# Six chunks in place of eight in the edge sort of a two-layer GNN kernel

## The chip, the cores and the metric

The kernel runs on one core of one Trainium2 chip. The metric is the device time of one execution in microseconds; lower is better. A core has TensorE (PE; its weight loads are listed apart as PEld), VectorE (DVE), ScalarE (ACT), GpSimd (POOL) and SyncE (SP), which follow queues of instructions of their own and meet at semaphores. DMAs are issued by SP, ACT and POOL.

## The reference

There are 12,500 nodes with 64 features and 200,000 edges, with `dst` sorted and `src` in any order. The first layer sums the edges' 64 attributes by source node, the second is an attention over the edges of each destination. Cut to what matters:

```
h = relu(layernorm(x))
aggr = segment_sum(edge_attr_64, src, 12500)          # by source: src isn't sorted
x = x + relu(concat(h, aggr) @ W1 + b1) @ W2 + b2
h = relu(layernorm(x))
z = h @ W_fc.T
a = leaky(z[src] @ w0 + z[dst] @ w3 + e2 terms + terms of the 2nd and 3rd moments of z[src], z[dst])
w = softmax of a over the edges of each dst
x = x + segment_sum(w * (z[src] + e2 @ W_edge.T @ W_e2n.T), dst, 12500)
```

## The kernel before

**Two halves.** The first half forms `aggr`; it is a sort of the edges by block of source node, with sums behind it. The second half gathers `z[src]` by indirect DMA and runs the attention. Dense layers lie between them. The change touches the first half alone.

**The sort.** The edges are cut into NM = 196 macros of 1024 (8 columns of 128; the last one has 320 edges). The nodes form NB = 98 blocks of 128. For each macro DVE writes block one-hots (`rank_onehots`, L1310), PE turns them into ranks (L979, L982), DVE picks them by a product (`rank`, L1328), ACT sums them into row numbers (`rank_out`, L725, then L728 writes the indices `idx`, and L733 in `row_sources` writes a column of the edge rows), and POOL scatters the edge rows into a scratch table in DRAM, eight indirect DMAs a macro, one for each column (`scatter`, L633). Buffers of edge rows and indices are four macros deep.

**Chunks.** `MS` lists how many macros each chunk has. Within a chunk the edges are sorted by block, each block padded to whole tiles of 128 rows. Before a chunk starts its edges are counted by block (`count_onehots`, also L1310, with `count` on PE, L948); `COUNTS` spreads these over the macros of the chunk before, for the second chunk over macros 3 to 5. Then `bases(c)` on DVE turns the counts into first rows (a chain of small operations with the scan L1353 over 784 columns). When a chunk's scatters are done, its table is read back in groups of `GRP` = 4 tiles: an SP load (`load_group`, L490), on DVE the distances to the block's first node (`sources_from`, L1407), two one-hot operations (L1413), on PE four matmuls (L1014), and on DVE four adds into the accumulator `work` (`add`, L1400). `tables(c)` makes the tables that tell each tile its block. A chunk of M macros is given GN = (NB + 8M)/4 groups, rounded up, whatever the data. `GROUPS` spreads chunk c-1's groups over the macros of chunk c, from its third on.

**The tail.** The last chunk has no chunk behind it. Its GN[7] = 57 groups are summed after the loop over the macros, when the last scatters have landed: SP loads (L522), DVE distances (`tail_sources`, L1559) and half the one-hots (`tail_onehots`, L1567), ACT the other half (L779, L783), PE a clearing matmul and four with two places each (`tail_group`, L1025, L1032), and DVE one add of four blocks (`tail_add`, L1581). The dense layers start when all are added.

**Scratch tables.** There are three, taken in turn as `BUF` says; `TILES` gives each the tiles of its largest chunk. They are zeroed before first use by four DMAs each from ACT's queue (`zero_fill`, L685): table 0 at the start, table 1 at macros 1, 3, 5 and 7, table 2 at macros 12, 16, 20 and 24 (`FILLS`).

**Other work in the loop.** Each macro's destinations are counted as well, with signs from ACT (`destination_signs`, L741, L743) and matmuls (L991), spread by `DSTS` from macro 8 to two before the last chunk. From macro 13 on every second macro carries `pair_work`, four small DVE operations of a normalization. At macro 4 DVE normalizes all nodes (L1492, L1494).

The order on each engine is that of the code, macro by macro: in the DVE program a macro has its rank product, the next macro's one-hots, then its groups and counts in turn. The lines that fix the sizes are these:

```
GN = [-(-(NB + G * MS[c]) // GRP) for c in range(NCH)]
BUF = (0, 1, 2, 1, 2, 1, 2, 1)
TILES = [max(GN[c] * GRP for c in range(NCH) if BUF[c] == b) for b in range(3)]
    GROUPS.update(share(list(range(G0[c - 1], G0[c])), A0[c] + LAG, A0[c + 1]))
    COUNTS.update(share(list(range(A0[c], A0[c + 1])), A0[c - 1] + (3 if c == 1 else LAG), A0[c] - LAG))
```

Of the kernel before, what the change touches and what calls it, by code (L numbers as in the profile page):

```python
# [42 lines left out]
SLOPE = 0.01  # L43
OFF = -1e30
FLOOR = -1e20
MS = (8, 20, 34, 38, 34, 26, 20, 16)
NCH = len(MS)
A0 = [sum(MS[:c]) for c in range(NCH + 1)]
GRP, LAG = 4, 2
GN = [-(-(NB + G * MS[c]) // GRP) for c in range(NCH)]  # L50
G0 = [sum(GN[:c]) for c in range(NCH + 1)]
# [8 lines left out]
ASIDE = GRP * AW  # L60
FIRST = MS[0] + 1
DST_FROM, DST_TO = 8, A0[NCH - 1] - 2
# [18 lines left out]
FILLS = {m: (b, (k,)) for b, first, gap in ((1, 1, 2), (2, A0[1] + 4, 4)) for k in range(4) for m in (first + k * gap,)}  # L81
CHUNK = [c for c in range(NCH) for _ in range(MS[c])]
assert sum(MS) == NM and max(GN) * GRP <= SMAX
assert (NB + GRP) * AW <= (NB + 1) * TW and NM % U == 0 and 0 < LR < P and LG + 1 < G and NB % CH == 0 and 0 < REST < NB
# [1873 lines left out]
```

How the kernel before makes its waits and increments, by code:

```python
    def __call__(self, ins):  # L93
        self.k += 1
        ins.then_inc(self.sem, 1)
        self.eng.wait_ge(self.sem, self.base + self.k)
# [339 lines left out]
        @block.sync  # L436
# [4 lines left out]
            def load_ea(s, m):  # L441
                rows = e64[bass.ds(m * ME, ME), :] if not isinstance(m, int) else e64[m * ME:(m + 1) * ME, :]
                sp.dma_start(ea_sb[:, s, :, 0:D], rows.rearrange("(p g) c -> p g c", g=G)).then_inc(s_ea[s], 16)
            def load_e2(it):
                sp.dma_start(e2_sb[:, bass.ds(it * (2 * G), 2 * G), :].rearrange("p (m g) c -> p m (g c)", g=G),
                             e2[bass.ds(it * (2 * ME), 2 * ME), :].rearrange("(m p g) c -> p m (g c)", p=P, g=G)
                             ).then_inc(s_e2, 16)
            sp.wait_ge(s_src, 16 * 8)
            for m in range(4):
                load_ea(m, m)
            with nc.allow_non_contiguous_dma(reason="small transposed weights"):
# [6 lines left out]
            sp.dma_start(b2_sb[:, :], b2.rearrange("(a d) -> a d", a=1).to_broadcast([P, D])).then_inc(s_w, 16)  # L461
            sp.dma_start(wfc_sb[:, :], W_fc).then_inc(s_w, 16)
            sp.dma_start(wedge_sb[:, :], W_edge).then_inc(s_w, 16)
            sp.dma_start(wm_sb[:, 0, :], W_m1).then_inc(s_w, 16)
            sp.dma_start(wm_sb[:, 1, :], W_m2).then_inc(s_w, 16)
            sp.wait_ge(s_zfill[0], 64)
            sp.wait_ge(s_xpad, 1)
            for p0, p1 in LANES:
# [56 lines left out]
            sp.wait_ge(s_tst, 144)
            sp.wait_ge(s_one, 1)
            for c in range(NB // CZ):
```

## Time and profile before

| | before |
|---|---|
| median of 3 runs | 4250.11 us (4249.18 to 4251.44) |
| profiled execution, its own time | 4251.76 us |
| its span, first to last instruction | 4249.9 us |
| busy: PE, DVE, ACT, POOL | 2236.7, 3025.6, 2174.1, 3008.9 us |
| scatters of the sort (L633) | 1563, busy 1516.2 us |
| gathers of the second half (L661) | 1563, busy 1485.1 us |
| last scatter issued at | 2032.10 us |
| last add of the tail (L1581) at | 2116.91 us |

The profile is of one execution. Times in rows of a timeline are microseconds from the start of the span; a row gives start, duration, engine, line, operation, output<-inputs, and in brackets the engine's idle time before it and what ended that. "issue" is idle time that no semaphore explains. A granted clock of 0.50 is the lower and 1.00 the upper of TensorE's two levels (1.2 and 2.4 GHz). Durations that ran side by side overlap, so busy times don't add up to the span.

### The profile page before, as it was taken

How to read it: one execution, taken by the hardware profiler on the slowest of the kernel's cores; microseconds unless marked ns; L12 is line 12 of the kernel's file. 1: busy time of each engine (PE TensorE's matmuls, PEld its weight loads, DVE VectorE, ACT ScalarE, POOL GpSimd, SP SyncE). 2: the span in 40 equal slices, each digit the busy share in tenths (PEclk: the TensorE clock that was granted, in tenths of full speed). 3: DMA queues.
4: the chain of work that ended last, by engine and by line, in shares of the span. 5: the costliest groups of instructions: out<-in, count | busy, mean ns of one | idle time of the engine just before them, and what ended most of it. 6: DMA issues, size and time to landing. Idle time of an engine off the chain costs nothing.

```text
span 4249.9 us, 58472 instructions
## 1 busy us (share of the span) xinstructions
PE 2236.7 (53%) x12290; PEld 1811.9 (43%) x12291; DVE 3025.6 (71%) x9203; ACT 2174.1 (51%) x9095; POOL 3008.9 (71%) x3151
## 2 busy tenths in 40 slices
PE   4566666766787787879785333232232332332332
PEld 1344544555666576768665222222222222222221
DVE  8775556666677777888666877777777777777776
ACT  2768777786877786732652433333333333333332
POOL 5777777777777777777107777777777777777773
PEclk6565655565555655655897555555555555555555
DMA  8553333333444444545311222222222222222222
GB/s 232 160 148 100 89 84 78 92 86 86 93 100 93 97 105 97 112 100 115 79 34 29 38 36 36 36 36 36 36 36 36 36 36 36 35 36 36 35 36 80
DMA packets 726919, 308.40 MB, mean 73 GB/s; under 512 B 661869, under 2 KB 662029, under 8 KB 726480
## 3 DMA queue, kind: packets, MB, share of 16 engines
q1 hardware_dynamic: 612608, 160.26, 19.1%
q0 software_dynamic: 100032, 105.80, 12.0%
q10 hardware_dynamic: 13968, 39.17, 2.6%
q14 instruction: 235, 1.93, 0.2%
q8 instruction: 76, 1.25, 0.1%
HBM read 206.21 MB, written 98.73 MB: 72 GB/s over the span
## 4 chain that ended last, share of the span: by engine, by line
POOL 48%; issue 19%; PE 11%; ACT 7%; DVE 7%; DMA 6%; DVEq 1%; SPq 1%; POOLq 0%; ACTq 0%
POOL zg L661 32%; POOL sorted_dram L633 16%; PE half_banks L1014 4%; DMA z_sb<-sorted_dram 3%; ACT z_sb L725 2%; ACT ohp L741 2%; ACT ohj L743 2%; DMA sorted_dram<-ea_sb,idx 2%; DVE work L1400 2%; PE half_banks L1032 1%; PE half_banks L1181 1%; DVE oh_all L1310 1%; DVEq L1389 1%; ACT half_banks L860 1%; PE half_banks L1116 1%
## 5 line engine op out<-in xcount | busy, mean ns | idle before, releaser
L633 POOL DMA_INDIRECT sorted_dram<-ea_sb,idx x1563 | 1516.2, 970 | 501.8 <-issue 460.8
L661 POOL DMA_INDIRECT zg<-z_dram,idx x1563 | 1485.1, 950 | 524.3 <-issue 524.3
L1014 PE MATMUL half_banks<-z_sb,zg 128*128 128x65 f32 x4280 | 919.3, 393 | 415.7 <-DVE work L1400 380.5
L1014 PEld LDWEIGHTS half_banks<-z_sb,zg 128*128 128x128 f32 x4280 | 882.1, 305 | 573.9 <-DVE zg L1413 532.3
L860 ACT ACTIVATE half_banks<-half_banks,f_s 128x80 f32<-128x80 f32 x1568 | 358.5, 316 | 896.6 <-DVE half_banks L1786 896.6
L1195 PE MATMUL low_banks<-ident,f_max 80*128 80x80 f32 x196 | 77.5, 395 | 1126.1 <-DVE f_max L1842 1126.1
L741 ACT ACTIVATE ohp<-trow,zg 128x128 bf16<-128x128 f32 x1568 | 477.2, 386 | 270.2 <-PE low_banks L991 262.5
L725 ACT ACTIVATE z_sb<-z_sb 128x98 f32<-128x98 f32 x1560 | 417.5, 269 | 316.8 <-DVE z_sb L1328 316.7
L1201 PE MATMUL low_banks<-zg,work 128*80 128x68 f32 x3136 | 470.8, 345 | 198.3 <-ACT work L875 198.3
L1195 PEld LDWEIGHTS low_banks<-ident,f_max 80*128 80x128 f32 x196 | 35.6, 182 | 1192.7 <-DVE f_max L1842 1192.7
L1400 DVE TENSOR_TENSOR work<-work,half_banks 128x65 f32 x2140 | 462.4, 216 | 106.2 <-DVE work L1400 58.0
L1201 PEld LDWEIGHTS low_banks<-zg,work 128*80 128x80 f32 x3136 | 432.8, 250 | 240.1 <-ACT work L875 240.1
L1413 DVE TENSOR_TENSOR zg<-half_banks,away 128x256 f32<-128x256 f32 x1070 | 445.3, 418 | 1.6 <-issue 0.7
L743 ACT ACTIVATE ohj<-trow,zg 128x98 bf16<-128x98 f32 x1568 | 436.7, 361 | 0.0
L1310 DVE TENSOR_TENSOR oh_all<-half_banks,sj_all 128x784 bf16<-128x784 f32 x392 | 377.1, 965 | 1.2 <-PE low_banks L948 0.5
L1407 DVE TENSOR_TENSOR away<-z_sb 128x4 f32<-128x4 f32 x535 | 85.2, 159 | 389.6 <-DMA z_sb<-sorted_dram 388.9
L725 ACT ACTIVATION_READ_ACCUMULATOR z_sb<-z_sb 128x1 f32 x1560 | 290.8, 186 | 0.0
L1816 DVE SCALAR_TENSOR_TENSOR work<-half_banks,work 128x640 f32<-128x640 f32 x196 | 161.7, 825 | 165.3 <-ACT work L864 165.3
L1819 DVE TENSOR_REDUCE f_top<-work 128x80 f32<-128x640 f32 x196 | 240.2, 1226 | 6.7
L868 ACT ACTIVATE f_fact<-f_ratio 80x2 f32<-80x2 f32 x196 | 39.9, 203 | 374.6 <-DVE f_ratio L1797 374.6
L1776 DVE TENSOR_SCALAR idx<-src_i 128x8 int32 (+1 forms) x196 | 35.2, 180 | 245.2 <-DMA zg<-z_dram,idx 208.9
L1328 DVE TENSOR_TENSOR z_sb<-low_banks,oh_all 128x784 f32<-128x784 f32 x196 | 189.6, 967 | 19.2 <-PE low_banks L982 17.6
(315 smaller groups left out, 3553.8 us busy)
## 6 DMA issues: line engine op xcount, KB each, us to landing
z_sb<-sorted_dram SPq DMA_DIRECT2D x592, 132.0 KB
ea_sb<-in_edge_attr_dram SPq DMA_DIRECT2D x195, 256.0 KB
sorted_dram<-ea_sb,idx POOLq DMA_INDIRECT x1563
zg<-z_dram,idx POOLq DMA_INDIRECT x1563
sorted_dram<-big_b ACTq DMA_DIRECT2D x4, 3333.0 KB, 14.4
sorted_dram<-big_b ACTq DMA_DIRECT2D x4, 3069.0 KB, 12.7
f_t<-t_dram SPq DMA_DIRECT2D x196, 40.0 KB, 2.9
sorted_dram<-big_b ACTq DMA_DIRECT2D x4, 1353.0 KB, 11.1
```

The lines of the kernel that those rows point to most:

```text
L633: g_.indirect_dma_start(out=sorted_dram[BUF[c]][:, :], out_offset=bass.IndirectOffsetOnAxis(ap=idx[0:n, m % 4, g:g + 1], axis=0), in_=ea_s ...
L661: g_.indirect_dma_start(out=zg[0:n, s, g, 0:ZW + 1], out_offset=None, in_=z_dram[:, :], in_offset=bass.IndirectOffsetOnAxis(ap=idx[0:n, s, ...
L725: ins = a_.activation(at, at, ACT.Copy, accum_out=pos_f[:, m % 4, g:g + 1])
L741: a_.activation(ohp[:, s, g, :], iota_h[:, :], ACT.Sign, bias=dst_p[:, d * G + g:d * G + g + 1], scale=-1.0)
L743: ins = a_.activation(ohj[:, s, g * NB:(g + 1) * NB], iota_h[:, 0:NB], ACT.Sign, bias=dst_j[:, d * G + g:d * G + g + 1], scale=-1.0)
L860: ins = a_.activation(f_masks[:, q % 2, g, :], f_masks[:, q % 2, g, :], ACT.Identity, bias=f_s[:, q % 2, g:g + 1])
L1014: ins = t_.matmul(banks[4 + n % 3][:, u * AW:(u + 1) * AW], oh_step[:, n % 3, u, :], es_sb[:, n % 4, u, 0:AW], start=True, stop=True)
L1201: ins = t_.matmul(banks[2 + q % 2][0:W, 0:RW], f_probs[:, q % 2, g, :], zg[:, q % SL, g, :], start=(g == 0), stop=(g == G - 1))
L1310: return v_.tensor_tensor(out.rearrange("p (g j) -> p g j", g=G), iota_ps[:, 0:NB].unsqueeze(1).to_broadcast([P, G, NB]), values[:, cols_o ...
L1400: v_.tensor_tensor(row, row, banks[4 + n % 3][:, u * AW:(u + 1) * AW].unsqueeze(1), ALU.add).then_inc(s_add, 1)
L1413: ins = v_.tensor_tensor(oh_step[:, n % 3, 2 * h:2 * h + 2, :], iota_ps.unsqueeze(1).to_broadcast([P, 2, P]), away[:, n % 3, 2 * h:2 * h + ...
L1819: v_.tensor_reduce(f_top[:, :], scores.rearrange("p g n -> p n g"), X_AXIS, ALU.max).then_inc(f_gmax, 1)
```

## The change

One line changes. The number of macros stays 196, and so do their order, the scatters and the gathers; everything that is computed from `MS` follows.

```
-MS = (8, 20, 34, 38, 34, 26, 20, 16)
+MS = (8, 22, 46, 50, 44, 26)
```

The chunks now start at macros 0, 8, 30, 76, 126 and 170 in place of 0, 8, 28, 62, 100, 134, 160 and 180. The scratch tables get 164, 500 and 468 tiles in place of 164, 404 and 372.

On SP, the queue's end: the loads of the last two macros' groups (L490), the short loads of the last macro, then the tail's loads (L522). Before:

```order
L482 DMA ea_sb<-in_edge_attr_dram 64x64
L490 DMA z_sb<-sorted_dram 128x4x66 x5
L502 DMA e_sb<-in_edge_attr_dram 128x16
L506 DMA e_sb<-in_edge_attr_dram 128x4
L506 DMA e_sb<-in_edge_attr_dram 64x2 x2
L506 DMA e_sb<-in_edge_attr_dram 128x10
L490 DMA z_sb<-sorted_dram 128x4x66 x5
L522 DMA z_sb<-sorted_dram 128x4x66 x57
```

and now:

```order
L482 DMA ea_sb<-in_edge_attr_dram 64x64
L490 DMA z_sb<-sorted_dram 128x4x66 x5
L502 DMA e_sb<-in_edge_attr_dram 128x16
L506 DMA e_sb<-in_edge_attr_dram 128x4
L506 DMA e_sb<-in_edge_attr_dram 64x2 x2
L506 DMA e_sb<-in_edge_attr_dram 128x10
L490 DMA z_sb<-sorted_dram 128x4x66 x5
L522 DMA z_sb<-sorted_dram 128x4x66 x77
```

Nothing moves there but the count of the tail's loads, 57 before and 77 now.

On SP, from macro 179's groups to macro 182's; before, a chunk ended with macro 179 (L443 loads the next macro's edge rows, L447 two macros' short attributes, L490 a group). Before:

```order
L490 DMA z_sb<-sorted_dram 128x4x66 x5
L443 DMA ea_sb<-in_edge_attr_dram 128x8x64 x2
L447 DMA e_sb<-in_edge_attr_dram 128x2x16
L443 DMA ea_sb<-in_edge_attr_dram 128x8x64
L490 DMA z_sb<-sorted_dram 128x4x66 x4
```

and now:

```order
L490 DMA z_sb<-sorted_dram 128x4x66 x5
L443 DMA ea_sb<-in_edge_attr_dram 128x8x64
L490 DMA z_sb<-sorted_dram 128x4x66 x5
L443 DMA ea_sb<-in_edge_attr_dram 128x8x64
L447 DMA e_sb<-in_edge_attr_dram 128x2x16
L490 DMA z_sb<-sorted_dram 128x4x66 x5
L443 DMA ea_sb<-in_edge_attr_dram 128x8x64
L490 DMA z_sb<-sorted_dram 128x4x66 x4
```

The two macros without groups at the switch are gone; groups now go on at 4 or 5 a macro.

On DVE, macro 3, with the counts of the second chunk (L1310 with a count; L1328 is macro 4's rank product). Before and now as one piece of the difference:

```order
 L1267 TENSOR_TENSOR zg<-zg,oh_all 128x1568
 L1268 SCALAR_TENSOR_TENSOR zg<-oh_all,zg 128x1568
-L1310 TENSOR_TENSOR oh_all<-half_banks,sj_all 128x784 x6
+L1310 TENSOR_TENSOR oh_all<-half_banks,sj_all 128x784 x7
 L1328 TENSOR_TENSOR z_sb<-low_banks,oh_all 128x784
 L1310 TENSOR_TENSOR oh_all<-half_banks,sj_all 128x784
```

One more counting one-hot stands ahead of macro 4's product. At macro 4 their number stays 7, at macro 5 it goes from 7 to 8.

## Rows read from the trace of the kernel before

**Rows 1.** The page's groups: line, engine, operation, count | busy, mean ns | idle before.
```profile
L633 POOL DMA_INDIRECT sorted_dram<-ea_sb,idx x1563 | 1516.2, 970 | 501.8 <-issue 460.8
L661 POOL DMA_INDIRECT zg<-z_dram,idx x1563 | 1485.1, 950 | 524.3 <-issue 524.3
```

**Rows 2.** Waits of POOL from 130 to 2035 us: total, times, longest.
```profile
POOL sorted_dram L633 <- issue: 443.1, 1453, 0.3
POOL sorted_dram L633 <- ACT ea_sb L733: 14.3, 47, 0.3
```

**Rows 3.** Stretches: length, busy (count) of PE, PEld, DVE, ACT, POOL; clock, DMA, GB/s.
```profile
400.00:600.00 200.00, 123.35 (x630) 95.16 (x629) 115.66 (x384) 161.27 (x759) 151.68 (x159) 0.62 0.37 91
1600.00:1800.00 200.00, 161.25 (x890) 136.31 (x889) 165.98 (x632) 148.46 (x709) 151.86 (x158) 0.64 0.47 104
```

**Rows 4.** Timeline of POOL and DVE at two of the scans L1353.
```profile
312.60 1.36 POOL L633 DMA_INDIRECT sorted_dram<-ea_sb,idx  x1 [0.30 <-issue]
...
1038.57 1.79 DVE L1353 TENSOR_TENSOR_SCAN z_sb<-ones_f,z_sb 128x784 f32<-128x784 f32 x1
...
1038.85 2.27 POOL L633 DMA_INDIRECT sorted_dram<-ea_sb,idx  x1 [0.30 <-issue]
```

**Rows 5.** Timeline at the start: DVE's seven counts of macro 4, POOL's first scatter of macro 5.
```profile
91.82 6.68 DVE L1310 TENSOR_TENSOR oh_all<-half_banks,sj_all 128x784 bf16<-128x784 f32 x7
...
102.77 0.96 POOL L633 DMA_INDIRECT sorted_dram<-ea_sb,idx  x1 [5.17 <-ACT ea_sb L733]
```

**Rows 6.** Timeline in the last chunk: products L1328, distances L1407, indices L728, a scatter.
```profile
1953.08 0.97 DVE L1328 TENSOR_TENSOR z_sb<-low_banks,oh_all 128x784 f32<-128x784 f32 x1
...
1964.55 0.97 DVE L1328 TENSOR_TENSOR z_sb<-low_banks,oh_all 128x784 f32<-128x784 f32 x1
...
1983.92 0.96 DVE L1328 TENSOR_TENSOR z_sb<-low_banks,oh_all 128x784 f32<-128x784 f32 x1
...
1987.19 0.21 ACT L728 ACTIVATE idx<-pos_f 128x8 int32<-128x8 f32 x1
1987.60 0.16 DVE L1407 TENSOR_TENSOR away<-z_sb 128x4 f32<-128x4 f32 x1
...
1994.25 0.96 DVE L1328 TENSOR_TENSOR z_sb<-low_banks,oh_all 128x784 f32<-128x784 f32 x1
...
1999.28 0.96 POOL L633 DMA_INDIRECT sorted_dram<-ea_sb,idx  x1 [0.30 <-issue]
...
2003.20 0.96 DVE L1328 TENSOR_TENSOR z_sb<-low_banks,oh_all 128x784 f32<-128x784 f32 x1
```

**Rows 7.** Timeline at the loop's end: the tables on DVE, the last scatter, first distances.
```profile
2028.59 0.33 DVE L1371 TENSOR_SCALAR z_sb<-z_sb,lane 128x228 f32<-128x228 f32 x1
...
2032.10 0.92 POOL L633 DMA_INDIRECT sorted_dram<-ea_sb,idx  x1 [0.30 <-issue]
...
2034.03 0.27 DVE L1591 TENSOR_SCALAR z_sb<-z_sb 1x228 int32<-1x228 f32 x1
...
2036.54 0.16 DVE L1559 TENSOR_TENSOR away<-z_sb 128x4 f32<-128x4 f32 x1 [2.24 <-DMA z_sb<-sorted_dram]
```

**Rows 8.** The tail: its first, seventh and last add; then the stretch as in rows 3.
```profile
2040.22 0.43 DVE L1581 TENSOR_TENSOR work<-work,half_banks 128x260 f32 x1 [1.60 <-PE half_banks L1032]
...
2047.88 0.43 DVE L1581 TENSOR_TENSOR work<-work,half_banks 128x260 f32 x1 [0.23 <-PE half_banks L1032]
...
2116.91 0.43 DVE L1581 TENSOR_TENSOR work<-work,half_banks 128x260 f32 x1 [1.00 <-PE half_banks L1032]
...
2042.00:2117.00 75.00, 66.28 (x494) 58.08 (x492) 49.87 (x162) 63.31 (x159) 0.00 (x0) 1.00 0.44 88
```

**Rows 9.** A zero fill (KB, us to landing); indices and first scatter of macro 18.
```profile
sorted_dram<-big_b ACTq DMA_DIRECT2D x4, 3069.0 KB, 12.7
...
231.95 0.21 ACT L728 ACTIVATE idx<-pos_f 128x8 int32<-128x8 f32 x1
...
235.58 0.95 POOL L633 DMA_INDIRECT sorted_dram<-ea_sb,idx  x1 [0.30 <-issue]
```

## The prediction

> **What bounds the kernel now.** I read the page's groups first, then who waits, then stretches of the sort, then its end. The page shows two streams of 1563 indirect transfers on GpSimd (POOL): the scatter of the sort (L633) and the gather of the second half (L661) [rows 1]. Only the sort is cut into chunks. In the sort, from 130 us to 2035 us, POOL's idle time is 443.1 us of "issue", in pieces of 0.3 us, and waits put down to ACT only 14.3 us, none over 0.3 us, which is the usual gap again [rows 2]. So one scatter follows another every 0.96 + 0.30 = 1.26 us, a macro of eight takes 10.1 us, and the pace doesn't depend on the rest: POOL is busy 151.7 us of 200 (159 scatters) where DVE is busy 115.7 us, and 151.9 us (158) where DVE is busy 166.0 us [rows 3]. While the scatters run, work on DVE, PE and ACT is covered. When the last one has been issued (2032.10 us, [rows 7]) the last chunk's groups are still to be summed: POOL has nothing to do, and the tail runs on DVE, ACT and PE from 2036.54 us to 2117 us [rows 7, 8]. Everything after waits for that. The chunk plan therefore has a covered part and a part in the open.
>
> **The count of groups.** A chunk of M macros needs (98 + 8M)/4 groups of four tiles, rounded up. Before: 41, 65, 93, 101, 93, 77, 65, 57 = 592, of which 535 are summed in the loop and 57 in the tail. After: 41, 69, 117, 125, 113, 77 = 542, of which 465 are in the loop and 77 in the tail. So the loop loses 70 groups and the tail gains 20.
>
> **Term 1, the 70 groups gone from the loop: 0.** In the loop five groups and a macro's other work take DVE 10.33 us, four groups with some more other work 8.95 us [rows 6], so a group costs it some 1.8 us, and 70 of them about 125 us. All lies beside scatters that keep 1.26 us whether DVE is loaded or not [rows 3], so it is worth nothing while the indices come in time. That cover is what term 5 looks at.
>
> **Term 2, 20 more groups in the tail: +27.6 us.** There is one add L1581 for each tail group; the first starts at 2040.22 us, the seventh at 2047.88 and the 57th at 2116.91 [rows 8]: from the seventh on 69.03 us for 50 groups, 1.38 us each. The six intervals ahead of it are shorter, 7.66/6 = 1.28 us. Added groups come at the steady end: 20 x 1.38 = 27.6 us. PE does the work of a group in four matmul pairs and a clearing matmul, ACT and DVE are not far behind (63.3 and 49.9 of 75 us busy, PE 66.3), and the granted clock is 1.00, the upper level of 2.4 GHz, for all of 2042 to 2117 us [rows 8]. Nothing is left to hide it: POOL is at 0. Bounds: 20 x 1.28 = 25.6 us, and by the whole tail, its start included, 20 x (2116.91 - 2036.54)/57 = 28.2 us.
>
> **Term 3, two chunk switches fewer: -1.9 us.** A switch isn't a stop for POOL, except at one instruction. At 1038.85 us a scatter takes 2.27 us in place of 0.96, while DVE runs the scan L1353 (1.79 us) [rows 4]. Six chunks, from the third on, have their scan in this stretch; the scatter beside it takes 1.36 us at the first of the six [rows 4], all lie between 1.36 and 2.28 us, and together they are 5.8 us over six of 0.96, so 1.0 us each. Two of the six scans go. The Trainium skill ("GPSIMD Engine Reference", section 8, Key points) says that GpSimd shares its SBUF interfaces with VectorE and loses to instructions with two SBUF inputs; the scan is one, and with its whole 1.79 us the term would be -3.6 us. By the rows I take -1.9, from -0.8 to -2.6.
>
> **Term 4, the start: +0.9 us.** The counts of the second chunk are made at macros 3, 4 and 5, before: 6, 7, 7, now: 7, 7, 8. At 102.77 us POOL has sat idle for 5.17 us and waits for the indices of macro 5, and DVE works without a gap ahead of them: six one-hots, the normalization, seven more one-hots in 6.68 us from 91.82 us on, and then the product L1328 from which ACT makes the indices [rows 5]. One more one-hot ahead of it is 6.68/7 = 0.95 us. The second added one comes at macro 5, behind that point; whether macro 6 waits for it I leave to the bounds, 0 (a wait elsewhere covers it) to 1.9.
>
> **Term 5, the tail's start: +0.5 us.** Three things move it. (a) DVE must keep up in the last chunk. There the loop now has 113 groups for 24 macros (4.71), before 65 for 14 (4.64). From one product L1328 to the next, a macro with 5 groups took 10.33 us (1983.92 to 1994.25), one with 4 groups and a pair's normalization 8.95 us (1994.25 to 2003.20) [rows 6]. Every other macro has that normalization, some 0.5 us, so 5 groups come to 10.6 us on average and 4 to 8.7: 17 x 10.6 + 7 x 8.7 = 241 us against 24 x 10.1 = 242 us of scatters. It just fits, and the indices written at 1987.40 us are first used at 1999.28, 11.9 us later [rows 6]. (b) The tables of the last chunk have 308 columns in place of 228. Their chain on DVE and PE runs from 2028.59 to 2034.30 us, 5.7 us [rows 7]; wholly scaled by 308/228 it is 2.0 us longer, and since part of each operation doesn't grow I take +1.4 us. Cover: DVE was done at 2034.30 us and then waited 2.24 us for the first tiles [rows 7]. (c) Through terms 3 and 4 the last scatter comes 1 us earlier, which eats more of that cover. Sum -0.5 to +1; slower macros do occur, 11.47 us for five groups from 1953.08 us on [rows 6]. I take +0.5, from -0.5 to +4.
>
> **Term 6, larger zero fills: 0.** Two of the three scratch buffers grow from 404 and 372 to 500 and 468 tiles, so a quarter of the second, the unit of a fill, goes from 3069 to 3861 KB. It takes 12.7 us to land [rows 9], after in proportion 16.0. They go out on ACT's queue, ahead of its index work, and fill the DMA engines; a scatter that lands late delays the groups and the index buffer. The thinnest margin is at macro 18: indices at 232.16 us, first scatter at 235.58 [rows 9], 3.4 us, about what a fill grows. I take 0, up to +3.
>
> Sum: 27.6 - 1.9 + 0.9 + 0.5 + 0 = +27.1 us. The profiled execution took 4251.76 us (span 4249.9), so 4278.9 on it; the median of the three runs is 4250.11, 1.65 us less, and on that the forecast is **4277 us** (+0.64%). All the gain asked of fewer groups falls where POOL covers it, and the loss where nothing does.
>
> **Rivals.**
> 1. DVE falls behind in the last chunk. If its 5-group macros run between 10.33 and 11.47 us, at 10.9, the 24 macros take 17 x 10.9 + 7 x 8.95 = 248 us, 5.6 us more than the scatters. POOL doesn't stop (11.9 us in hand), but the tail starts late by 5.6 less the 1 us of cover left: 4277 + 4.6 = 4282. For it: the row of 11.47. Against it: 241 us is the sum of the usual macros, and after twelve macros at 4.6 groups 11.9 us were still in hand [rows 6]. Chance 8%.
> 2. PE's clock. If the longer tail doesn't keep the upper level, its matmuls run at 1.2 GHz. PE is busy for 66.28 us over 54 groups, 1.2 us each [rows 8]; twice that for 20 groups is at most +24 us: 4301. Against it: PE was busy for 66.3 us of 75 and the upper level held to the end of the tail [rows 8]; the added groups are the same work for longer. Chance 3%.
> 3. Not slower. The scatters could be slowed by DVE's group work, only evenly, so that I can't see it; 70 groups fewer would then make POOL faster. It decides from 27.1/70 = 0.39 us per group: above that the kernel is faster, and at 0.39 it gives 4250. Only L1407 (0.16 us) has both inputs in SBUF like the scan; if its whole time were lost on POOL the gain would be 70 x 0.16 = 11 us, so 4266. (That is the case by the rule of the Trainium skill's page of term 3; the rows bear it out for the long scan alone.) Against it: 159 and 158 scatters in 200 us with DVE at 115.7 and 166.0 us busy [rows 3]; that leaves no 1% for it. Chance 4%: 1 for more than the full price (faster), 2 for the full price (the same), 1 for the 4266.
> 4. The larger fills stall POOL early at several macros, 3 to 4 us: 4281. Chance 5%.
>
> **How the numbers follow.** The forecast's case has 78%; 2% is for something unseen, split between faster and the same. Its own range is 25.6 - 2.6 + 0 - 0.5 = +22.5 to 28.2 - 0.8 + 1.9 + 4 + 3 = +36.3 with every bound at its end; ends don't come together, and I take +21 to +34 with the run's own 1 to 2 us: 4271 to 4284, which also takes in rivals 1 and 4. What a measurement here can tell from no change is about 0.2%, 8.5 us: slower starts at 4258.6 us. Only rival 3 at its price, or something unseen, gives less: slower 95%, the same 3%, faster 2%.
>
> **What would show it.** Right: POOL's last scatter ends within 2 us of 2033 us; L1581 has 77 adds at 1.38 us; the tail ends 26 to 28 us later, and all behind it is shifted by as much and unchanged; DVE's busy time falls by some 100 us (70 groups of 1.8 us less, 20 tail groups of 1 us more) without any gain. Term 3: four scatters beside L1353 that are longer than 1.3 us after the one of the second chunk, not six. Term 5: the wait of the first L1559 for its DMA shrinks to 0 to 2 us. Wrong: scatters before 2033 us that wait over 1 us for ACT's L733 (rival 4), an interval in which POOL's count per 200 us rises over 159 (rival 3), or a granted clock under 1.0 in the tail (rival 2).

## The result, and the profile after

The changed kernel takes 4276.81 us in the median against 4249.95 us before, a ratio of 1.0061 (95% interval 1.0048 to 1.0075): 26.9 us slower. Its median is over four executions, one of which took 4641.24 us and is set aside in the ratio; the median of the other three is 4276.30 us. The forecast was 4277.0 us, from 4271 to 4284. A later comparison gave +32.2 us, and it shows which term of the sum was thin; it stands among the experiments as e_after2. The profiled execution took 4277.32 us, its span is 4275.5 us.

First the page's groups of the kernel after (line, engine, operation, count | busy, mean ns | idle before); they answer to [rows 1]:

```profile
L633 POOL DMA_INDIRECT sorted_dram<-ea_sb,idx x1563 | 1514.7, 969 | 502.7 <-issue 461.7
L661 POOL DMA_INDIRECT zg<-z_dram,idx x1563 | 1485.1, 950 | 524.1 <-issue 524.1
...
L1407 DVE TENSOR_TENSOR away<-z_sb 128x4 f32<-128x4 f32 x465 | 74.1, 159 | 542.9 <-DMA z_sb<-sorted_dram 542.4
```

Both streams of POOL are what they were, to 1.5 us of busy time in 1516 and none in 1485. There are 465 groups in the loop in place of 535. DVE's busy time fell by 94 us (3025.6 to 2931.8) and PE's by 65 us, and the kernel became slower: the work that went was not what anyone waited for. It turned into waits; DVE's idle time before L1407 went from 389.6 to 542.9 us.

The stretches of after (busy and count of PE, PEld, DVE, ACT, POOL; granted clock, DMA share, GB/s), as in [rows 3] and, from 2042 us on, [rows 8]:

```profile
400.00:600.00 200.00, 111.45 (x584) 82.98 (x582) 103.37 (x320) 166.27 (x776) 151.81 (x159) 0.61 0.35 87
1600.00:1800.00 200.00, 143.17 (x686) 115.47 (x687) 134.41 (x493) 124.00 (x622) 152.13 (x158) 0.56 0.39 90
1830.00:2030.00 200.00, 192.06 (x812) 171.81 (x811) 170.66 (x731) 48.66 (x342) 151.74 (x159) 0.50 0.52 112
2042.00:2144.00 102.00, 90.16 (x669) 79.05 (x668) 67.79 (x220) 87.39 (x219) 0.00 (x0) 1.00 0.46 92
```

POOL issues 158 or 159 scatters in 200 us, as before, with DVE 12 to 32 us less busy in the first two stretches. In the third, the dense last chunk, the pace holds too. The tail keeps the upper clock (1.00, 2.4 GHz) for its 102 us.

The end of the loop and the tail in the timeline of after, answering to [rows 7] and [rows 8]:

```profile
2029.59 0.43 DVE L1371 TENSOR_SCALAR z_sb<-z_sb,lane 128x308 f32<-128x308 f32 x1
...
2031.47 0.92 POOL L633 DMA_INDIRECT sorted_dram<-ea_sb,idx  x1 [0.31 <-issue]
...
2036.03 0.31 DVE L1591 TENSOR_SCALAR z_sb<-z_sb 1x308 int32<-1x308 f32 x1
2036.27 0.14 DVE L1559 TENSOR_TENSOR away<-z_sb 128x4 f32<-128x4 f32 x1
...
2039.93 0.43 DVE L1581 TENSOR_TENSOR work<-work,half_banks 128x260 f32 x1 [2.00 <-PE half_banks L1032]
...
2047.34 0.43 DVE L1581 TENSOR_TENSOR work<-work,half_banks 128x260 f32 x1 [0.23 <-PE half_banks L1032]
...
2143.99 0.42 DVE L1581 TENSOR_TENSOR work<-work,half_banks 128x260 f32 x1 [1.05 <-PE half_banks L1032]
```

The last scatter is issued 0.63 us earlier and the first add starts 0.29 us earlier. Then 77 adds stand in place of 57, and the last starts 27.08 us later. From there to the end it is 2131.49 us, before 2133.00. So the profiled difference of 25.57 us is -0.63 at the last scatter, +0.34 to the first add, +27.37 in the tail and -1.51 behind it. The bracket that is missing at the first L1559 matters too: before, DVE waited 2.24 us there for the first tiles [rows 7]; now its tables come last.

### The profile page after: what moved, and what is told of

The parts are those of the page before. It is cut to its first block, busy times and chain, and to the rows that moved or that the text cites. A ratio compares the mean times of both kernels' runs of the same rounds, so it can differ in the third digit from the quotient of the medians.

```text
span 4275.5 us, 56914 instructions
## 1 busy us (share of the span) xinstructions
PE 2171.5 (51%) x11890; PEld 1737.4 (41%) x11891; DVE 2931.8 (69%) x8737; ACT 2196.7 (51%) x9155; POOL 3007.5 (70%) x3151
## 3 DMA queue, kind: packets, MB, share of 16 engines
q1 hardware_dynamic: 586208, 153.50, 18.2%
q0 software_dynamic: 100032, 105.80, 11.8%
## 4 chain that ended last, share of the span: by engine, by line
POOL 48%; issue 19%; PE 12%; DVE 7%; ACT 7%; DMA 5%; DVEq 1%; SPq 1%; POOLq 0%; ACTq 0%
POOL zg L661 32%; POOL sorted_dram L633 16%; PE half_banks L1014 5%; DMA z_sb<-sorted_dram 3%; DMA sorted_dram<-ea_sb,idx 2%; ACT ohp L741 2%; ACT z_sb L725 2%; ACT ohj L743 2%; PE half_banks L1032 2%; DVE work L1400 1%; PE half_banks L1181 1%; DVE oh_all L1310 1%; PE low_banks L948 1%; DVEq L1389 1%; ACT half_banks L860 1%
## 5 line engine op out<-in xcount | busy, mean ns | idle before, releaser
L1014 PE MATMUL half_banks<-z_sb,zg 128*128 128x65 f32 x3720 | 826.6, 404 | 523.8 <-DVE work L1400 489.7
L1014 PEld LDWEIGHTS half_banks<-z_sb,zg 128*128 128x128 f32 x3720 | 787.6, 313 | 682.3 <-DVE zg L1413 653.3
L741 ACT ACTIVATE ohp<-trow,zg 128x128 bf16<-128x128 f32 x1568 | 477.2, 387 | 241.0 <-PE low_banks L991 232.2
L1400 DVE TENSOR_TENSOR work<-work,half_banks 128x65 f32 x1860 | 401.6, 216 | 85.4 <-DVE work L1400 47.2
L1407 DVE TENSOR_TENSOR away<-z_sb 128x4 f32<-128x4 f32 x465 | 74.1, 159 | 542.9 <-DMA z_sb<-sorted_dram 542.4
L743 ACT ACTIVATE ohj<-trow,zg 128x98 bf16<-128x98 f32 x1568 | 436.8, 361 | 0.0
L1413 DVE TENSOR_TENSOR zg<-half_banks,away 128x256 f32<-128x256 f32 x930 | 387.2, 418 | 1.5 <-issue 0.7
L1310 DVE TENSOR_TENSOR oh_all<-half_banks,sj_all 128x784 bf16<-128x784 f32 x392 | 376.3, 966 | 1.4 <-PE low_banks L948 0.5
L1328 DVE TENSOR_TENSOR z_sb<-low_banks,oh_all 128x784 f32<-128x784 f32 x196 | 189.6, 967 | 14.1 <-PE low_banks L982 12.6
## 6 DMA issues: line engine op xcount, KB each, us to landing
sorted_dram<-big_b ACTq DMA_DIRECT2D x4, 3861.0 KB, 16.1
```

The costliest lines, as they stand in the source:

```text
L741: a_.activation(ohp[:, s, g, :], iota_h[:, :], ACT.Sign, bias=dst_p[:, d * G + g:d * G + g + 1], scale=-1.0)
L743: ins = a_.activation(ohj[:, s, g * NB:(g + 1) * NB], iota_h[:, 0:NB], ACT.Sign, bias=dst_j[:, d * G + g:d * G + g + 1], scale=-1.0)
L1014: ins = t_.matmul(banks[4 + n % 3][:, u * AW:(u + 1) * AW], oh_step[:, n % 3, u, :], es_sb[:, n % 4, u, 0:AW], start=True, stop=True)
L1310: return v_.tensor_tensor(out.rearrange("p (g j) -> p g j", g=G), iota_ps[:, 0:NB].unsqueeze(1).to_broadcast([P, G, NB]), values[:, cols_o ...
L1400: v_.tensor_tensor(row, row, banks[4 + n % 3][:, u * AW:(u + 1) * AW].unsqueeze(1), ALU.add).then_inc(s_add, 1)
L1413: ins = v_.tensor_tensor(oh_step[:, n % 3, 2 * h:2 * h + 2, :], iota_ps.unsqueeze(1).to_broadcast([P, 2, P]), away[:, n % 3, 2 * h:2 * h + ...
```

## The experiments

They ran on three chips, where the kernel before had medians of 4249.94 us (chip 11: e_tail77, e_tail97, e_pad70, e_scan4), 4254.95 us (chip 14: e_first20, e_first32, e_steep, e_tail55) and 4250.53 us (chip 12: e_big_tables, e_keep57, e_tail53, e_after2). Times are given against those. Moments and waits are compared with the one trace of the kernel before, which is from none of these three groups of runs; each kernel's trace is of a single execution. The rival theories were that the loss comes with large chunks, large tables or fewer switches, and not with the tail's count; and that groups in the loop are not free.

### The tail alone, at two lengths

```
-MS = (8, 20, 34, 38, 34, 26, 20, 16)
+MS = (8, 20, 34, 38, 34, 36, 26)        # e_tail77
+MS = (8, 20, 34, 38, 34, 26, 36)        # e_tail97
```

> Seven chunks 8, 20, 34, 38, 34, 36, 26: the tail has the 77 groups of the changed kernel, while the first five chunks stay as before, the largest table stays 404 tiles and the zero fills don't grow. The loop sums 490 groups (45 fewer). Theory (the loss is the tail's 20 groups at 1.38 us): +27.6 for them, -1.0 for one scan fewer beside a scatter, so +26 to +27 us against the kernel before, 77 adds L1581 at 1.38 us, first-to-last about 104 us. Rival (the loss comes from larger chunks, fills or tables, or from fewer switches, and not from the tail's count): well under +20 us. Rival (each loop group slows the scatters by 0.39 us, hidden by something else in the changed kernel): 45 fewer give -17, so +10 us.

> Seven chunks 8, 20, 34, 38, 34, 26, 36: the tail has 97 groups, 40 more than before; the loop sums 470. Theory: the tail is in the open and linear, 40 x 1.38 = +55.2, -1.0 for one scan fewer, +54 us. Rival (the first added groups are dear or cheap and the next are not, or the tensor engine's clock falls in a longer tail): off that line, with the lower clock for the last 20 groups up to +24 us more, +78 us. Rival (a last chunk with only 2.3 groups a macro leaves the vector engine more time, so the tail starts earlier): up to 2 us less, +52 us.

Measured: 4272.16 us, +22.2 (1.0055, 1.0039 to 1.0070), and 4302.09 us, +52.2 (1.0123, 1.0107 to 1.0138). The last add of e_tail97, the 97th, in its timeline, and the tail's stretch (its clock is 0.99 because the lower level lasts until 2044.3 us; from there to the last add it is the upper):

```profile
2040.32 0.43 DVE L1581 TENSOR_TENSOR work<-work,half_banks 128x260 f32 x1 [1.66 <-PE half_banks L1032]
...
2172.72 0.43 DVE L1581 TENSOR_TENSOR work<-work,half_banks 128x260 f32 x1 [0.98 <-PE half_banks L1032]
...
2042.00:2173.00 131.00, 115.71 (x856) 101.97 (x854) 87.00 (x282) 111.38 (x280) 0.00 (x0) 0.99 0.47 93
```

The tail is close to a straight line. From first to last add:

| kernel | tail groups | first to last add |
|---|---|---|
| e_tail53 | 53 | 71.50 us |
| e_tail55 | 55 | 74.41 us |
| before | 57 | 76.69 us |
| after | 77 | 104.06 us |
| e_tail77 | 77 | 104.72 us |
| e_tail97 | 97 | 132.40 us |

(132.40 - 71.50)/44 = 1.38 us a group, the price of the sum. Tables and fills of the size of before gave it in e_tail77 as in the changed kernel, so the tail's count is the cause. In total e_tail77 missed the expected 26 to 27 us and e_tail97 the 54: the last add came 25.87 and 55.81 us later than before, but from it to the end the two took 2126.37 and 2127.12 us in place of 2133.00. This is taken up at the end.

### 70 groups more in the loop

```
-GN = [-(-(NB + G * MS[c]) // GRP) for c in range(NCH)]
+GN = [-(-(NB + G * MS[c]) // GRP) + (0, 35, 20, 15, 0, 0, 0, 0)[c] for c in range(NCH)]
```

> The kernel before with 35, 20 and 15 empty groups more in the second, third and fourth chunk (tiles that hold no edges; they are loaded, made one-hot, multiplied and added like the others): 70 groups more in the loop, the tail stays 57. Theory (loop groups are covered by the scatters): 0, within 0.5 us of the kernel before, while the vector engine's busy time rises by about 125 us. The tables grow to 464 and 452 tiles, with the fills, which may cost up to 1 us. Rival (loop groups slow the scatters by 0.39 us each): +27 us. Rival (only the distances L1407 do, 0.16 us each): +11 us.

Measured: 4246.92 us, -3.0 (0.9993, 0.9984 to 1.0002). DVE's busy time is 3131.2 us, 105.6 more. The stretch from 400 to 600 us of e_pad70:

```profile
400.00:600.00 200.00, 162.75 (x826) 133.23 (x826) 148.09 (x539) 163.24 (x770) 151.81 (x159) 0.56 0.45 107
```

DVE 148.09 us busy in place of 115.66 [rows 3], and the same 159 scatters. The last scatter is issued 1.25 us later than before; 0.95 of it lies at the scans and 0.52 in one wait behind a fill, so nothing is left for the 70 groups, where 0.39 us each would be 27. The total of -3.0 us lies outside the 0.5 us that were expected. It isn't a gain of the sort: the last add comes 2.43 us later than before (1.25 of it at the last scatter), and the stretch behind it is 6.24 us shorter in the profiled execution. Term 1 is 0, and rival 3 is out.

### The cover has an edge

```
+MS = (8, 20, 38, 40, 38, 36, 16)        # e_steep
```

> Chunks 8, 20, 38, 40, 38, 36, 16: the tail is 57 groups as before and one switch fewer, but the 97 groups of the chunk of 36 must be summed beside 14 macros, 6.9 a macro in place of 4.64. Theory (a loop group costs the vector engine about 1.85 us, covered only up to some 4.7 groups a macro): a macro takes 10.6 + 1.93 x 1.85 = 14.2 us, 14 of them 198 us against 141 us of scatters, +57 less 10 to 12 us that the vector engine is ahead: +45 to +50 us, with waits of the scatters for ACT's indices or, behind the loop, a first L1559 that no longer waits for its DMA. Rival (loop groups are free at any density, another engine carries them): -1 us, the scan fewer.

Measured: 4305.24 us, +50.3 (1.0120, 1.0105 to 1.0136). In its last chunk, two products of DVE and POOL's first scatters of two macros:

```profile
1994.24 0.97 DVE L1328 TENSOR_TENSOR z_sb<-low_banks,oh_all 128x784 f32<-128x784 f32 x1
...
2008.47 0.97 DVE L1328 TENSOR_TENSOR z_sb<-low_banks,oh_all 128x784 f32<-128x784 f32 x1
...
1998.60 0.96 POOL L633 DMA_INDIRECT sorted_dram<-ea_sb,idx  x1 [4.27 <-ACT ea_sb L733]
...
2012.82 0.96 POOL L633 DMA_INDIRECT sorted_dram<-ea_sb,idx  x1 [4.41 <-ACT ea_sb L733]
```

A macro takes 14.23 us here, as worked out (14.2), and POOL waits 4.3 to 5.0 us at each from macro 187 to 194. In the mean, groups in the loop are free only as long as DVE finishes a macro within the 10.1 us of its scatters.

### The counts at the start

```
+MS = (8, 20, 48, 50, 44, 26)            # e_first20: the changed kernel, second chunk as before
+MS = (8, 32, 30, 38, 30, 22, 20, 16)    # e_first32: the kernel before, second chunk of 32
```

> The changed kernel with chunks 8, 20, 48, 50, 44, 26: the second chunk has 20 macros again, the tail (77) and the number of switches are those of the changed kernel. Theory (one more counting one-hot ahead of macro 4's product holds up macro 5's first scatter by up to 0.95 us): that scatter at about 102.1 us, 0.9 us earlier than in the changed kernel (103.01), where five kernels with 20 macros there had it between 101.9 and 102.8; in all +25 to +27 us against the kernel before. Rival (the start is covered by another wait): the same 103.0 us. Rival for the whole loss (the second chunk of 22 causes it): near 0.

> The kernel before with chunks 8, 32, 30, 38, 30, 22, 20, 16: the tail 57, all groups 592 and seven switches as before; the counts at macros 3, 4, 5 are 10, 11, 11 in place of 6, 7, 7. Theory (the start is bound by the vector engine): macro 5's first scatter 4 x 0.95 = 3.8 us later, about 106 us; the four more one-hots at macro 4 delay macro 6 by up to 3.8 more; +4 to +8 us in all. Rival (the counts are covered by an earlier wait, on the loads or the fill): within 1 us. Cost by count alone, all 12 added one-hots in the open: +11.5 us.

Measured: 4283.50 us, +28.6 (1.0067, 1.0051 to 1.0082), and 4266.38 us, +11.4 (1.0026, 1.0016 to 1.0035). The start of e_first32, macro 3's product and macro 5's first scatter:

```profile
58.02 0.96 DVE L1328 TENSOR_TENSOR z_sb<-low_banks,oh_all 128x784 f32<-128x784 f32 x1
...
109.75 0.95 POOL L633 DMA_INDIRECT sorted_dram<-ea_sb,idx  x1 [11.49 <-ACT ea_sb L733]
```

and of the kernel after:

```profile
57.82 0.96 DVE L1328 TENSOR_TENSOR z_sb<-low_banks,oh_all 128x784 f32<-128x784 f32 x1
...
103.01 0.96 POOL L633 DMA_INDIRECT sorted_dram<-ea_sb,idx  x1 [5.19 <-ACT ea_sb L733]
```

From the one to the other it is 51.73 us with eight more one-hots ahead (four at macro 3, four at macro 4), 45.19 us after with one more, and 44.15, 44.15 and 44.13 us in the kernel before, e_tail77 and e_first20, which have none: (51.73 - 44.15)/8 = 0.95 us each, and +1.04 for the one. So the counts are in the open. I had expected 106 us in e_first32 because I had left out macro 4's counts; all of the 12 stand in the open but for a part of the last four (the first scatter of macro 8 comes 8.9 us later). The total of +11.4 us is above the +4 to +8 of the theory and on the +11.5 by count alone; the 2.5 us beyond macro 8's 8.9 aren't located. That e_first20's scatter came at 102.95 us and not at 102.1 is no evidence against it: all its rows start 1 us later than the changed kernel's, macro 3's product at 58.82 us; in the kernel before it is at 58.62 us. Moments ahead of the counts move by 1 us between executions, and in the changed kernel this ate the microsecond.

e_first20 was to be at +25 to +27 us, a little faster than the changed kernel, and isn't. Its trace has a wait of 4.22 us for ACT's indices at macro 22, in the shadow of a fill of 3993 KB. That led to the next.

### The zero fills alone

```
-TILES = [max(GN[c] * GRP for c in range(NCH) if BUF[c] == b) for b in range(3)]
+TILES = [164, 500, 468]                 # e_big_tables
```

> The kernel before with the scratch tables of the changed kernel (164, 500, 468 tiles in place of 164, 404, 372), so that only the zero fills grow, from 3333 and 3069 to 4125 and 3861 KB a quarter. Theory: the fills of table 2 hold back a load of a group for 10 to 13 us, the vector engine waits and hands its macro's indices on late; the scatters have 3 us in hand there before, so +0 to +2 us, at macros 17 to 27. Rival (the fills cost at several macros, as in the kernel with 484 tiles, where one macro was 3.9 us late): +3 to +5 us. Rival (no cost at all): 0, with no wait of a scatter over 0.3 us after macro 10.

> The changed kernel itself beside these three on their chip, so that its parts can be subtracted: +26 to +28 us against the kernel before. Theory: what is left when the large chunks' effect (the run with the tail kept at 57) is taken off is 20 x 1.38 = 27.6 us, within 3. Rival (the loss depends on the chip): off that by more than 5 us.

Measured on chip 12: e_big_tables 4256.17 us, +5.6 (1.0013, 1.0004 to 1.0022); the changed kernel 4282.72 us, +32.2 (1.0075, 1.0059 to 1.0090). The waits are in the rows of e_big_tables, a load of a group at DVE and the scatters of three macros:

```profile
223.63 0.17 DVE L1407 TENSOR_TENSOR away<-z_sb 128x4 f32<-128x4 f32 x1 [13.67 <-DMA z_sb<-sorted_dram]
...
187.31 0.95 POOL L633 DMA_INDIRECT sorted_dram<-ea_sb,idx  x1 [3.16 <-ACT ea_sb L733]
...
240.75 0.96 POOL L633 DMA_INDIRECT sorted_dram<-ea_sb,idx  x1 [3.23 <-ACT ea_sb L733]
...
281.75 0.96 POOL L633 DMA_INDIRECT sorted_dram<-ea_sb,idx  x1 [0.90 <-ACT ea_sb L733]
```

and of e_after2, with its DMA row of the fill (KB, median us to landing):

```profile
sorted_dram<-big_b ACTq DMA_DIRECT2D x4, 3861.0 KB, 18.1
...
223.94 0.16 DVE L1407 TENSOR_TENSOR away<-z_sb 128x4 f32<-128x4 f32 x1 [15.62 <-DMA z_sb<-sorted_dram]
...
281.17 0.95 POOL L633 DMA_INDIRECT sorted_dram<-ea_sb,idx  x1 [5.51 <-ACT ea_sb L733]
```

In the first profile of the changed kernel the same fill and the same load:

```profile
sorted_dram<-big_b ACTq DMA_DIRECT2D x4, 3861.0 KB, 16.1
...
220.85 0.16 DVE L1407 TENSOR_TENSOR away<-z_sb 128x4 f32<-128x4 f32 x1 [13.18 <-DMA z_sb<-sorted_dram]
```

Above the usual gap, the scatters waited 6.4 us in e_big_tables (at macros 13, 18 and 22), 6.9 us in e_after2 and 1.0 us in the first profile of after. Of the 1.0 us, 0.9 stand at macro 26's second scatter, which the profile puts down to "issue" and not to the indices; the cause there stays open. Before, DVE's waits for a group's load at the first three fills were 7.82, 6.93 and 7.23 us, and no scatter waited. So the fill keeps the group's tiles from DVE, DVE stands still, hands the indices of its macro on late, and POOL's reserve of 3.4 us [rows 9] is used up or not. With fills of 16.1 us it nearly holds, with fills of 18.1 us it doesn't. The fill's time alone doesn't decide it: in e_tail97 the fills of 3201 KB landed in 13.7 us, and macro 18's first scatter still waited 1.4 us above the gap, behind a load's wait of 12.45 us.

About half of DVE's wait comes from a step ahead of the load. SP issues it behind L443, which waits for a scatter to land. The waits of SP from 200 to 215 us and its issue of the group's load, in e_after2:

```profile
SPq L443 <- DMA sorted_dram<-ea_sb,idx: 14.3, 1, 14.3
...
215.48 1.79 SPq L490 DMA_DIRECT2D z_sb<-sorted_dram  x2
```

DVE's wait of 15.62 us begins at 208.32 us, so 7.16 us pass before the load is issued and 8.45 from there to its use. In the kernel before it was 3.57 and 3.36 us (issued at 212.54 us, used at 215.90). L443 waits 13.3 us there, and 6.8 and 8.3 us at the two macros ahead, where no fill is under way. So beside a fill both come late, the scatters' landings and the load.

The theory's bound of +2 us fell; rival 4 holds on this chip. The loss of the tail doesn't depend on it: e_after2's tail is 104.73 us from first to last add.

The test that e_after2 was made for failed by its own terms. It asked for the difference to the kernel with the tail kept (e_keep57, next, +14.7 us on the same chip) to be 27.6 us within 3, and it is 32.2 - 14.7 = 17.5. But e_keep57 has 14.4 us of waits in a chunk that the changed kernel doesn't have, so the two totals can't be subtracted. The tails can: 104.73 - 76.73 = 28.0 us.

In the three traces of these rows and at the fills of macros 12, 16 and 20 (nine places), the load's wait ended 1.4 to 2.2 us after the fill had landed in eight of them. In the ninth, where the load had been issued 0.7 us after the fill, it ended 18.2 us after its issue and 2.1 us before the fill landed. The DMA share is 0.99 there (e_after2, 247 to 266 us), against 0.43 in the kernel before from 400 to 410 us, where no fill is under way. The Trainium skill ("DMA: Bandwidth & Descriptors", section Queues, rings and completion order) states that the semaphore increment of a DMA lands only after every earlier write of that DMA engine, across its queues. By that rule a small load behind a large fill ends with the fill; eight of nine places agree, the ninth doesn't, and no run here tells it from plain sharing of the engines.

### Large chunks, the tail kept

```
+MS = (8, 24, 48, 50, 30, 20, 16)        # e_keep57
```

> Seven chunks 8, 24, 48, 50, 30, 20, 16: the large second to fourth chunks and larger tables (500 and 484 tiles) as in the changed kernel, 510 groups in the loop, but the tail of 57 groups as before. Theory (the loss sits in the tail's count alone): -1.0 for one scan fewer, +1 to +3 at the start for 24 counts (8, 8, 8 at macros 3, 4, 5), 0 to +4 for the fills: +0 to +6 us against the kernel before. Rival (the loss comes from large chunks or from fewer switches): +20 us or more.

Measured: 4265.22 us, +14.7 (1.0033, 1.0021 to 1.0045), more than expected and less than the rival. The tail is 76.73 us from first to last add, that of before to 0.04 us. What came on top are waits of the scatters where I had looked for none, in the chunk from macro 160 to 179:

```profile
1826.93 0.97 DVE L1328 TENSOR_TENSOR z_sb<-low_banks,oh_all 128x784 f32<-128x784 f32 x1
...
1838.61 0.97 DVE L1328 TENSOR_TENSOR z_sb<-low_banks,oh_all 128x784 f32<-128x784 f32 x1
...
1850.38 0.96 POOL L633 DMA_INDIRECT sorted_dram<-ea_sb,idx  x1 [4.19 <-ACT ea_sb L733]
...
1896.38 0.96 POOL L633 DMA_INDIRECT sorted_dram<-ea_sb,idx  x1 [5.16 <-ACT ea_sb L733]
```

From macro 160 to 180 they add up to 14.4 us, those beside the fills to 4.4 us. The last scatter is issued 18.4 us later than before, and the stretch behind the tail is 4.4 us shorter. This chunk has 85 groups in 18 macros, 4.72 each, no more than the last chunk of the changed kernel (4.71), in which POOL never waits. The difference is in what else a macro holds: in a chunk that has one behind it, each macro also has a counting one-hot L1310 (0.97 us on DVE) and, on ACT ahead of the indices, the destination signs L741 and L743 (4.7 us). From macro 163 to 177 a macro takes DVE 10.77 us in the mean, against 10.16 us in the changed kernel's last chunk (macros 174 to 194) and 10.1 us of scatters. (The 11.68 us of the rows, 1826.93 to 1838.61, are five groups with a pair's normalization; like for like, in the same two stretches, it is 11.4 to 11.8 here and 10.7 to 11.4 there, and without the pair 10.8 to 10.9 and 10.3 to 10.6.) That eats POOL's reserve, and then the signs count: at macros 168, 169, 172 and 176, where POOL waits, it is 9.7 to 10.8 us from the product L1328 to L733, and 3.4 us where no signs stand ahead. The waits at macros 160 and 180 are at the two ends of the chunk, where `bases` stretches a macro of DVE to 16 us. So the cover ends earlier in inner chunks. 4.3 groups a macro passed without a wait in e_tail55 (4.31 and 4.35), 4.7 didn't here.

### Shorter tails

```
+MS = (8, 21, 40, 44, 28, 22, 18, 15)        # e_tail55
+MS = (8, 21, 34, 36, 28, 22, 18, 15, 14)    # e_tail53
+BUF = (0, 1, 2, 1, 2, 1, 2, 1, 2)           # e_tail53
```

> The other direction: chunks 8, 21, 40, 44, 28, 22, 18, 15, so that the tail has 55 groups, two fewer than before, the same number of switches, and 4.05 to 4.69 groups a macro in the last four chunks. Theory: -2 x 1.38 = -2.8 us, +0 to +1 for one more counting one-hot at macro 3, +0 to +1 for the larger tables' fills; about -2 us. Rival (the vector engine falls behind in three dense chunks in a row): slower, +2 us or more.

> Nine chunks 8, 21, 34, 36, 28, 22, 18, 15, 14 with a tail of 53 groups, four fewer than before, and one switch more; up to 4.7 groups a macro in the last two chunks. Theory: -4 x 1.38 = -5.5, +1.0 for the scan, +0 to +1 at the start: -4 us. Rival (the vector engine falls behind at 4.6 to 4.7 groups a macro in two short chunks in a row): first L1559 without a wait, and 0 to +5 us.

Measured: e_tail55 4253.96 us, -1.0 (0.9998, 0.9989 to 1.0007); e_tail53 4254.30 us, +3.8 (1.0010, 1.0001 to 1.0019). The tails shrank as they should, by 2.28 and 5.19 us. e_tail53 lost more than that in the inner chunk with 61 groups in 13 macros (4.69): its scatters wait 12.4 us from macro 167 to 182, 3.91 and 5.30 us the longest. Its rival expected a first L1559 without a wait, but DVE waits 2.16 us for its tiles there: it fell behind earlier and caught up. Its +3.8 us is what its rival said (0 to +5), but not by the way that it named. e_tail55, at -1.0 where about -2 was expected, can't be told from the kernel before (0.9989 to 1.0007). Neither is a version that beats it.

### The scan beside a scatter

```
+                for _ in range(3 if c > 1 else 0):
+                    ch(v_.tensor_tensor_scan(base_sb, ones_f[:, 0:1].to_broadcast([P, OW]), cs_sb[:, 0:OW], 0.0,
+                                             ALU.mult, ALU.add))
                 v_.tensor_tensor_scan(base_sb, ones_f[:, 0:1].to_broadcast([P, OW]), cs_sb[:, 0:OW], 0.0, ...
```

> The kernel before with the scan L1353 made four times in a row in place of once for the chunks from the third on (same result each time): 18 scans more, each 1.79 us, beside the scatters. Theory (a scatter beside a scan is longer by about 1.0 us on average, as the six show together): +18 us, up to 18 x 1.79 = +32 us if its whole time is lost when scans stand in a row; at each of the six places about four long scatters. Rival (the long scatter at a chunk's switch has another cause, such as the counts' copy or the fills, and the scan is covered): within 1 us of the kernel before.

Measured: 4263.07 us, +13.1 (1.0031, 1.0019 to 1.0043). At one of the six places:

```profile
1041.12 5.45 DVE L1354 TENSOR_TENSOR_SCAN z_sb<-ones_f,z_sb 128x784 f32<-128x784 f32 x3
1041.31 2.37 POOL L633 DMA_INDIRECT sorted_dram<-ea_sb,idx  x1 [0.31 <-issue]
1043.99 1.52 POOL L633 DMA_INDIRECT sorted_dram<-ea_sb,idx  x1 [0.30 <-issue]
1045.81 1.53 POOL L633 DMA_INDIRECT sorted_dram<-ea_sb,idx  x1 [0.31 <-issue]
1046.61 1.79 DVE L1356 TENSOR_TENSOR_SCAN z_sb<-ones_f,z_sb 128x784 f32<-128x784 f32 x1
1047.64 1.52 POOL L633 DMA_INDIRECT sorted_dram<-ea_sb,idx  x1 [0.30 <-issue]
```

Each scan lengthens one scatter, so the cause of the long scatters is the scan. The total is below the +18 us of the theory. But my price for scans in a row was wrong: the first costs what its phase says, and each of the next only 0.56 us, since POOL then goes at one scatter a scan, 1.83 us in place of 1.26. 18 x 0.56 = 10 us; another 3 us are waits at macros 134 and 180, where DVE came late.

## Why the prediction was right, and where it wasn't

**Term 1 (0).** Right. 70 groups less changed nothing that shows, and 70 more in e_pad70 moved the last scatter by no more than its scans and one wait do. The price of a covered group on DVE was put too high: 1.5 us by e_pad70 (105.6/70), not 1.8.

**Term 2 (+27.6).** 27.37 us in the first profile, 28.04 in e_after2. The pitch of 1.38 us held to the 97th group, and the clock with it; rival 2 is out. This term is the result.

**Term 3 (-1.9).** -1.2. The four scans of after cost 0.75, 1.03, 1.35 and 1.54 us beyond 0.96, 4.7 together against 5.8 for six. The cost of one scan depends on where in its 1.26 us POOL is: over the 69 single scans of thirteen traces (all but e_scan4's) it is 0.37 to 1.55 us, 1.06 in the mean. Two fewer are worth 2.1 on average, and any one trace can be a microsecond off.

**Term 4 (+0.9).** The mechanism is right at +1.04 for one one-hot, and 0.95 each by e_first32. It can't be seen in the time of the first profile (macro 5's scatter +0.24, macro 7's -0.31 us), because what lies ahead came 0.8 us earlier, and because the second chunk's scan, which the term left out, stands between the two and cost 0.54 us less than before (0.74 in place of 1.28).

**Term 5 (+0.5).** From the last scatter to the first L1559 it took 0.36 us longer; the tables of 308 columns now end last, as (b) and (c) had it. DVE kept up in the last chunk, so rival 1 is out for this plan; e_steep shows its mechanism at 6.9 groups a macro, and e_keep57 and e_tail53 in inner chunks already at 4.7.

**Term 6 (0, up to +3).** This is the step that was too narrow. The row was read rightly (16.0 us forecast for the fill, 16.1 measured), and the margin of 3.4 us was the right one. The term named the first link, a scatter that lands late, but gave the chain behind it no size: SP and the group's load wait beside the fill, which stops DVE for 11 to 13 us in place of 7 to 8 (for up to 15.6 on chip 12). The cost at the scatters was 1.0 us in the first profile and 6.9 us on chip 12, where the tables alone cost 5.6 us in the median. Rival 4 had 5% and should have had far more.

That the median came within 0.2 us of the forecast (0.7 us by the three executions) is partly luck: the fills (+1.0), the start and the scans differ from their terms by 1 us each, and the stretch behind the tail gave 1.5 us back. On chip 12 the same kernel is at 4282.7 us, near the upper end of the range.

## What to carry to other kernels

In a pipeline that is bound by one engine, count only what stands outside its cover: here 20 groups of 1.38 us outside weigh more than 70 of 1.5 us inside. Cutting covered work to zero gains nothing, and cover has an edge that must be looked for stage by stage (4.7 units a macro pass in one chunk and not in the one before it, whose macros carry two more small jobs). And ask of each larger transfer which small load stands behind it, and how much reserve the chain from that load to the bound engine has.

## What the hardware showed that I had not expected

**A scatter ends a fixed time after the scan.** At 1038.57 us a scan of 1.79 us begins and the scatter beside it ends at 1041.12 us [rows 4], 0.76 us after it; in e_scan4 the scatters end at 1043.68, 1045.51, 1047.34 and 1049.16 us, one scan apart. The scatter doesn't slow down: it is held until a scan is over. In the fourteen traces 107 of the 110 scatters that begin inside a scan L1353 (and its copies in e_scan4) end 0.76 or 0.77 us after it; the three others began within 0.02 us of its start. None of the 62 that had begun ahead of the scan and ran into it, by up to 0.94 us, took more than 0.96 us. So a scatter is held only when it begins second. The scan is held in neither case: 79 of the 80 that began with a scatter under way take 1.79 us, like the rest. The same holds at macro 4 of the kernel before, beside L1494 (a TENSOR_TENSOR with both inputs in SBUF, 83.76 us, 6.69 us long):

```profile
84.32 6.96 POOL L633 DMA_INDIRECT sorted_dram<-ea_sb,idx  x1 [0.30 <-issue]
```

It ends 0.83 us after L1494. The Trainium skill ("GPSIMD Engine Reference", section 8, Key points) has the conflict, but doesn't say there which of the two waits; here it is the scatter alone. These runs add that work with the same two SBUF inputs but short (L1407, 0.16 us) costs POOL nothing that shows, 70 groups more or fewer.

**Fills differ between runs.** The same 3861 KB took 16.1 us to land in the first trace of the changed kernel, and 17.6 and 18.1 us in the two of chip 12, while the pace of the scatters (1.26 us) was the same. Whether this is the chip can't be said. On chip 14 the kernel before is 5 us slower; in e_first20 and e_first32, which ran there, it is 1968.76 us from the first gather to the last in place of 1966.3, and 1.265 us from scatter to scatter in place of 1.263.

**The end is worth some microseconds.** From the last tail add to the end it took between 2126.4 and 2135.8 us in the fourteen traces, with the same code. One part can be named, the small round trips through DRAM at the end of the chain of waits. In the kernel before:

```profile
4207.79 3.48 DMA tab_dram<-tab
4211.41 2.96 DMA tab<-tab_dram
```

and in e_pad70:

```profile
4207.82 1.48 DMA tab_dram<-tab
4209.45 1.88 DMA tab<-tab_dram
```

Such a pair takes 3.1 us less in the second. Why one of them is slow in one kernel and not in another stays open; it wasn't tried. It sets a floor of some 3 us to what totals can tell in this kernel, and is why the parts above are compared at the last scatter and the last add.
